# Cross-attention with a routed FFN: keys' diagonals by DMA, the shifts' split and the residual on GpSimd

**Profiler page.** The page is one execution under the profiler, slowest core; times in us unless marked ns, Lnnn a source line. Parts: engine busy times, 40 slices in busy tenths (PEclk is TensorE's granted clock), DMA queues, the critical chain, the costliest instruction groups (busy, mean ns, idle before and its releaser), DMA issues.

```text
span 305.6 us, 4615 instructions
## 1 busy us (share of the span) xinstructions
PE 281.0 (92%) x1328; PEld 206.8 (68%) x1328; DVE 194.4 (64%) x362; ACT 194.8 (64%) x307; POOL 110.0 (36%) x154
## 2 busy tenths in 40 slices
PE   0398989999998999899999999999999999999894
PEld 0254646556554676778888888888888888888673
DVE  2989999898994679358455364463553644634554
ACT  2157878778788455587665765666657666666431
POOL 2796554344260418044322332233223322330220
PEclk9999999999999999999999999999999999999999
DMA  6700000000020101365545354353453543663103
GB/s 221 276 0 1 2 1 1 2 0 0 0 70 2 34 0 32 85 223 174 179 143 164 106 177 132 120 175 117 134 175 103 156 153 120 173 239 104 34 0 139
DMA packets 16269, 30.30 MB, mean 99 GB/s; under 512 B 2144, under 2 KB 10976, under 8 KB 16128
## 3 DMA queue, kind: packets, MB, share of 16 engines
q1 hardware_dynamic: 16112, 29.89, 30.3%
q10 hardware_dynamic: 144, 0.26, 0.3%
HBM read 28.96 MB, written 1.18 MB: 99 GB/s over the span
## 4 chain that ended last, share of the span: by engine, by line
PE 77%; DVE 13%; issue 3%; ACT 3%; POOL 2%; DMA 1%; DVEq 0%; POOLq 0%; ACTq 0%
PE ps L464 28%; PE ps L434 26%; PE ps L312 6%; PE ps L342 5%; PE ps L331 4%; DVE shift L819 3%; PE ps L302 2%; PE ps L350 2%; PE ps L322 2%; DMA x_all<-x_in 1%; DVE qsplit L831 1%; DVE xn L777 1%; POOL w_lo L1132 1%; PE ps L395 1%; DVE qsplit L786 1%
## 5 line engine op out<-in xcount | busy, mean ns | idle before, releaser
L1047 DVE TENSOR_TENSOR act_lo<-act,act_hi 128x1024 fp32r<-128x1024 f32 x33 | 41.5, 1258 | 72.1 <-ACT act_hi L639 72.1
L464 PE MATMUL ps<-act_hi,w_hi 128*128 128x512 f32 x136 | 53.6, 394 | 1.3 <-DVE act_lo L1047 1.1
L464 PE MATMUL ps<-act_lo,w_hi 128*128 128x512 f32 x136 | 53.4, 392 | 0.0
L464 PE MATMUL ps<-act_hi,w_lo 128*128 128x512 f32 x136 | 53.0, 390 | 0.0
L1043 DVE TENSOR_TENSOR act<-probs,gate_bc 128x1024 f32<-128x1024 f32 x30 | 45.0, 1499 | 11.7 <-DMA gate_bc<-gate_scratch 8.5
L434 PE MATMUL ps<-xT_hi,w_hi 128*128 128x512 f32 x128 | 51.0, 398 | 0.5 <-POOL w_lo L1132 0.5
L434 PE MATMUL ps<-xT_lo,w_hi 128*128 128x512 f32 x128 | 50.7, 396 | 0.0
L434 PE MATMUL ps<-xT_hi,w_lo 128*128 128x512 f32 x128 | 50.6, 396 | 0.0
L1132 POOL TENSOR_TENSOR w_lo<-w_raw,w_hi 128x256 fp32r<-128x256 f32 x32 | 29.2, 912 | 58.9 <-ACT w_hi L609 58.9
L1137 POOL TENSOR_TENSOR w_lo<-w_raw,w_hi 128x256 fp32r<-128x256 f32 x34 | 27.0, 794 | 63.9 <-ACT w_hi L614 63.9
L819 DVE TENSOR_REDUCE shift<-ps 128x4 f32<-128x512 f32 x64 | 43.4, 682 | 6.1 <-PE ps L312 5.9
(11 more groups left out here) (123 smaller groups left out, 384.4 us busy)
## 6 DMA issues: line engine op xcount, KB each, us to landing
gate_bc<-gate_scratch SPq DMA_DIRECT2D x30, 512.0 KB, 4.0
w_raw<-w_in SPq DMA_DIRECT2D x68, 128.0 KB, 2.0
v_all<-v_in SPq DMA_DIRECT2D x1, 1024.0 KB, 9.9
krep<-gate_scratch SPq DMA_DIRECT2D x2, 512.0 KB, 5.0
out<-x_all SPq DMA_DIRECT2D x4, 256.0 KB, 2.2
x_all<-x_in SPq DMA_DIRECT2D x1, 768.0 KB, 6.2
krep<-krep_in SPq DMA_DIRECT2D x1, 768.0 KB, 7.6
krep<-krep_in ACTq DMA_DIRECT2D x1, 256.0 KB, 4.3
```

The lines of the kernel that those rows point to most:

```text
L464: last = pe.matmul(ps[:, 2 * c + h, :], w[p][:, c, :], a[p][:, toks], start=first and k == 0, stop=final and k == 2)
L1047: dve.tensor_tensor(act_lo[j % 2][:, :], act[j % 2][:, :], act_hi[j % 2][:, :].bitcast(F32), ALU.subtract) \
```

**Old kernel.**

- median of three runs: 307.69 us (307.27 to 308.34)
- the profiled execution, its span: 307.36 us, 305.6 us
- busy: PE / VectorE / ScalarE / GpSimd: 281.0 / 194.4 / 194.8 / 110.0 us
- 12 to 23 us: PE, VectorE, GpSimd busy, of 11.0: 9.24, 9.71, 10.07 us
- 34 to 44 us: PE, VectorE, GpSimd busy, of 10.0: 8.91, 9.77, 5.85 us
- 63 to 73 us: PE, VectorE, GpSimd busy, of 10.0: 9.96, 9.32, 3.68 us
- maxima L819, 64 of them: 43.4 us, 682 ns each
- filling `k_pad`, L1096, 16 of them: 16.7 us, 1047 ns each

**Computes.**

```python
x = x + xattn(layernorm(x), ctx, ctx)   # 32 query heads, 8 key heads, head width 8
x = x + ffn(layernorm(x))               # 2 shared experts and 32 routed ones, 6 chosen per token

# xattn
scores = einsum('bkgsd,bktd->bkgst', qh, kh) / sqrt(8)
out = einsum('bkgst,bktd->bkgsd', softmax(scores), vh)
# ffn: gate from sigmoid(x @ Wr.T + br), top 4 of 8 groups, top 6 experts
h = square(relu(xf @ w1.T)) @ w2.T
acc = acc + gate[:, e, None] * h
```

**Patch.**

`k_pad` is cleared once by GpSimd. For each batch and half the sync engine then issues four DMAs of 32 rows x 128 floats (16 KB) that copy the diagonal blocks out of `k_hi`, which now holds the summed terms; GpSimd no longer multiplies them in. Both parts of the shift's split and the residual add go from VectorE to GpSimd, `att` has two buffers, and the half-1 transposes of the shifted queries are issued one step later. On GpSimd the batches are written out instead of a loop, and the power of the last norm stands between the splits of the shared experts' weights.

```diff
+            def fill_keys(b):
+                chunk = [first <= b < end for first, end in KEY_PARTS].index(True)
+                for half in range(KVH):
+                    sp.wait_ge(k_terms_ready, chunk + 1)
+                    if b < 2:
+                        sp.wait_ge(k_pad_cleared, b + 1)
+                    else:
+                        sp.wait_ge(st_done, KV * (b - 2) + KV4 * (half + 1))
+                    for k in range(KV4):
+                        rows = slice(k * ROWS, (k + 1) * ROWS)
+                        sp.dma_start(k_pad[b % 2][rows, half, k, :].bitcast(F32),
+                                     k_hi[rows, b, half * P:(half + 1) * P].bitcast(F32)) \
+                          .then_inc(k_pad_filled[b % 2][half], 16)
...
             sp.dma_start(wr[:, :, :], wr_in).then_inc(wr_loaded, 16)
+            fill_keys(0)
             sp.dma_start(br[:, :], br_in.partition_broadcast(P)).then_inc(br_loaded, 16)
             sp.dma_start(fold[:, :], fold_in).then_inc(fold_loaded, 16)
+            fill_keys(1)
...
-                    pe.wait_ge(k_pad_ready, KVH * b + half + 1)
+                    pe.wait_ge(k_pad_filled[p][half], 16 * KV4 * fills)
...
-                    if back and n == 1:
-                        shifted_queries(b - 1, 1 - p, 1)
...
                     if n == 2:
                         queries(b, p, 1)
+                    if back and n == 2:
+                        shifted_queries(b - 1, 1 - p, 1)
...
# VectorE loses shift_hi, shift_lo and residual; GpSimd gets them:
+            def shifts(b, p, half):
+                heads = slice(half * (HEADS // KVH), (half + 1) * (HEADS // KVH))
+                shift_row = shift[:, :, :].rearrange("p n k -> p (n k)")
+                pool.wait_ge(s_reduced, KV * b + KV4 * (half + 1))
+                pool.tensor_copy(qsplit[p][:, heads, 3, 0].bitcast(F32R), shift_row[:, heads]).then_inc(shift_hi_ready, 1)
+                pool.wait_ge(shift_hi_ready, KVH * b + half + 1)
+                pool.tensor_tensor(qsplit[p][:, heads, 3, 1], shift_row[:, heads], qsplit[p][:, heads, 3, 0], ALU.subtract) \
+                    .then_inc(shift_ready, 1)
+            def residual(b, half):
+                cols = slice(half * P, (half + 1) * P)
+                pool.wait_ge(att_ready, KVH * b + half + 1)
+                pool.tensor_tensor(x1[:, b, cols], x_all[:, b, cols], att[half][:, :, :].rearrange("p h d -> p (h d)"), ALU.add) \
+                    .then_inc(x1_ready, 1)
...
             power_and_newton(0, slice(EARLY, B), 2, 0, ln1_ready)
-            for n in range(EARLY, len(KEY_PARTS)):
-                key_parts(n)
+            key_parts(EARLY)
+            shifts(0, 0, 0)
+            shifts(0, 0, 1)
+            key_parts(EARLY + 1)
+            shifts(1, 1, 0)
+            key_parts(EARLY + 2)
+            shifts(1, 1, 1)
...
+            for b in range(2, B):
+                p = b % 2
+                if b > 2:
+                    shifts(b - 1, 1 - p, 1)
+                    values(b, p)
...
+                if 2 < b < B - 1:
+                    queries(b + 1, 1 - p)
+                residual(b - 2, 0)
+                shifts(b, p, 0)
+                residual(b - 2, 1)
...
+            residual(B - 1, 0)
+            residual(B - 1, 1)
+            w2_lo_of(0, -2)
+            power(1, slice(B // 2, B), 4).then_inc(power_ready, 1)
+            w2_lo_of(0, -1)
             w1_lo_of(0, 0)
             w1_lo_of(0, 1)
-            power(1, slice(B // 2, B), 4).then_inc(power_ready, 1)
```

More of the change, by code:

```diff
@@ L72, in xattn_moe_kernel @@
         coef = consts[:, P:P + 1]
-        own = consts[:, P + 1:]
         fold = sb("fold", [2 * EXPERTS, EXPERTS])
@@ L97, in xattn_moe_kernel @@
         rden = sb("rden", [P, HEADS // KVH])
-        att = sb("att", [P, HEADS // KVH, HD])
+        att = [sb(f"att{n}", [P, HEADS // KVH, HD]) for n in range(KVH)]
         wr = sb("wr", [P, C, EXPERTS])
@@ L163, in xattn_moe_kernel @@
         cleared = sem("cleared")
-        k_hi_ready, k_less_ready, k_parts_ready, k_pad_ready, v_ready = (
-            sem("k_hi_ready"), sem("k_less_ready"), sem("k_parts_ready"), sem("k_pad_ready"), sem("v_ready"))
+        k_hi_ready, k_less_ready, k_terms_ready, v_ready = (
+            sem("k_hi_ready"), sem("k_less_ready"), sem("k_terms_ready"), sem("v_ready"))
+        k_pad_cleared = sem("k_pad_cleared")
+        k_pad_filled = [[sem(f"k_pad_filled{n}_{half}") for half in range(KVH)] for n in range(2)]
         q_norm_ready, q_hi_ready, q_lo_ready, q_split_ready = (sem("q_norm_ready"), sem("q_hi_ready"), sem("q_lo_ready"),
@@ L251, in gates @@
                   .then_inc(gate_bc_loaded[j % 2], 16)
-            for j in range(-SHARED, SHARED):
+            for j in range(-SHARED, 0):
+                weights1(0, j)
+                weights2(0, j)
+            for b in range(2, B):
+                fill_keys(b)
+            for j in range(SHARED):
                 weights1(0, j)
@@ L303, in queries, with scores @@
                 last.then_inc(t1_done, 1)
-            def scores(b, p, n):
+            def scores(b, p, n, fills):
                 half, g = divmod(n, GROUP)
                 if g == 0:
-                    pe.wait_ge(k_pad_ready, KVH * b + half + 1)
+                    pe.wait_ge(k_pad_filled[p][half], 16 * KV4 * fills)
                     pe.wait_ge(t1_copied, FILLS * b + half + 1)
@@ L357, in attention @@
                 for n in range(KV):
-                    scores(b, p, n)
+                    scores(b, p, n, i + step // 2 + 1)
                     if back:
@@ L585, in attention @@
                 weights_of(b - 1, range(0, 2))
-                copy_shifted(b - 1, 1 - p, 1)
                 if late:
@@ L590, in attention @@
                 copy_queries(b, p, 1)
+                copy_shifted(b - 1, 1 - p, 1)
                 weights_of(b - 1, range(3, 6))
@@ L817, in maxima @@
                 for n in ns:
+                    if n % KV4 == 0:
+                        wait_reuse(dve, shift_ready, KVH * (b - 1) + n // KV4 + 1)
                     dve.wait_ge(s_done, KV * b + n + 1)
@@ L820, in maxima @@
                                       AX_X, ALU.max, negate=True).then_inc(s_reduced, 1)
[L822 to L832, removed]
             def denominators(b, half):
@@ L842, in divide @@
                 dve.wait_ge(rden_ready, KVH * b + half + 1)
-                wait_reuse(dve, x1_ready, KVH * b + half)
-                dve.tensor_tensor(att[:, :, :], att_out[:, :, 0:HD], rden[:, :].unsqueeze(2).to_broadcast([P, HEADS // KVH, HD]),
+                wait_reuse(dve, x1_ready, KVH * (b - 1) + half + 1)
+                dve.tensor_tensor(att[half][:, :, :], att_out[:, :, 0:HD], rden[:, :].unsqueeze(2).to_broadcast([P, HEADS // KVH, HD]),
                                   ALU.mult).then_inc(att_ready, 1)
[L847 to L851, removed]
             def statistics(b):
@@ L907, in attention @@
                     maxima(b, range(n, n + 1))
[L908 to L913, removed]
+                    if late and n in (1, 2, 4, 5):
+                        half, part = divmod(n - 1, 3)
+                        (denominators, divide)[part](b - 2, half)
+                    if late and n == 7:
                         statistics(b - 2)
-                    if n == 3:
-                        shift_lo(b, p, 0)
                     if between is not None:
                         between(n)
-                shift_hi(b, p, 1)
-                shift_lo(b, p, 1)
             def finish(b, half):
@@ L925, in finish @@
                 divide(b, half)
-                residual(b, half)
             dve.wait_ge(x_loaded[1], 16)
@@ L1079, in _ @@
                 pool.memset(qsplit[n][:, :, 3, :], 0.0).then_inc(cleared, 1)
+            for n in range(2):
+                pool.memset(k_pad[n][:, :, :, :].rearrange("p h k t -> p (h k t)").bitcast(F32), 0.0).then_inc(k_pad_cleared, 1)
             def queries(b, p, groups=len(LATER)):
@@ L1155, in key_parts @@
                 pool.wait_ge(k_less_ready, n + 1)
-                pool.tensor_tensor(k_parts[:, first:end, :], k_parts[:, first:end, :], krep[:, first:end, :], ALU.add) \
-                    .then_inc(k_parts_ready, 1)
+                pool.tensor_tensor(k_hi[:, first:end, :], k_parts[:, first:end, :], krep[:, first:end, :], ALU.add) \
+                    .then_inc(k_terms_ready, 1)
             def q_lo_of(n):
@@ L1168, in _ @@
                 key_parts(b)
-                keys(b, b, b + 1)
                 if b == 0:
@@ L1175, in _ @@
             power_and_newton(0, slice(EARLY, B), 2, 0, ln1_ready)
-            for n in range(EARLY, len(KEY_PARTS)):
-                key_parts(n)
-            keys(2, 0)
+            key_parts(EARLY)
[5 more added lines that the diff above has]
+            shifts(1, 1, 1)
             values(2, 0)
@@ L1181, in _ @@
             queries(3, 1, 1)
[L1182 to L1195, removed]
+            for b in range(2, B):
```

(20 more changed lines are left out.)

**Estimate beforehand.** It took VectorE to bound the attention up to about 44 us, then TensorE's order of work, with TensorE's experts from 130 us untouched. 307.7 - 2.5 (early part) - 0.5 (steady batches) = 304.7 us, 8 times in 10 between 301.3 and 309.3.

**Outcome.** The edit cost 0.74% of the run time.

The changed kernel takes 309.43 us, the median of 9 executions (307.97 to 310.86), against 307.27 us for the kernel before (9 executions, 307.19 to 308.60). The ratio is 1.0074 with a 95% interval of 1.0055 to 1.0093, so it is slower by about 2.2 us. The prediction was 304.7 us, between 301.3 and 309.3: a gain was forecast and a loss came, and the time lies 0.1 us above the range.

The account below looks back on a forecast made before the run.

Parts of the forecast that it names:

- The stalls of VectorE: Ends of batches 0 and 2: the 16-number splits no longer hold VectorE ahead of the next maxima, saving 4.0 us.
- GpSimd's lateness: Early batches: busy GpSimd reaches the moved split only behind the second chunk of key terms, taking back 1.0 us.
- the steady turns: Steady batches: turns hardly move; VectorE's relief and later transposes may give 0.1 us in each of five, 0.5 us.
- The first fill: Start: the first fill of the keys' buffer queues behind the loads of the values, costing up to about 0.5 us.
- The steady refill: Steady batches: four issues of 0.45 us, the last landing after 2.0 us, take 3.35 us, just inside 3.5 us.
- The way to the slow side: Steady batches: refills take 4.1 us, adding 3.6 us over six; with late splits, about 310.5 us; slower overall: 0.22.
- the earlier power and the residual's hops: End of attention: power ahead of two splits gains about 0.5 us, which the residual's hops over GpSimd take back.

**Why the prediction was wrong.**

The main cause of the slower time is the fill of the keys' diagonals by 64 small DMAs. Put alone into the kernel before, it took 309.18 us against 307.31; taken out of the changed kernel, it left 307.33 of 309.43. The second cause is the new end of the attention, where GpSimd adds the last two batches' residuals and splits weights around the last norm: with the end alone put back the kernel took 307.73 us. What is left when both are undone gains: 305.85 against 307.17. Taken out one after the other the parts are -1.3 us for the moved splits, the other residuals and the later transposes, +1.5 for the end (307.33 - 305.85) and +2.1 for the fill (309.43 - 307.33). Taken the other way they come out nearly the same, so they are close to independent: the fill costs 1.9 us with the old end (307.73 - 305.85) and 1.9 alone in the kernel before, the end 1.7 us beside the fill (309.43 - 307.73).

Step by step:

- **The stalls of VectorE are worth 4.0 us, less 1.0 for GpSimd's lateness, and the steady turns 0.5 more** (a turn is the time from one batch's first score to the next one's)**.** Right in kind, too large. The splits no longer hold up the maxima (VectorE's idle time ahead of them rose from 6.1 to 24.8 us), but GpSimd reaches the first split only behind the key terms of batches 2 and 3, at 22.09 us. Without the DMA fill PE waited 1.89 us for it, and batch 1 started at 23.73 us instead of 21.68. So the early stall at the end of batch 0 wasn't saved but exchanged for a wait of 2 us, twice what was taken back for it. The gain came later, in turns of 8.9 to 9.2 us where there had been 9.3 to 10.3. Net 1.3 us in place of 3.5.
- **The first fill costs up to 0.5 us.** This step failed, and it is the one behind the main loss. It counted only the landing behind the value load, and that cost 1.45 us at the first score (the fourth DMA landed 4.06 us after its issue). It left out that 16 issues of 0.6 us hold the sync queue for 10.0 us, that the weight loads behind them go out at 20.45 instead of 5.28 us, and that ScalarE copies these weights in order ahead of batch 1's queries. With the fill alone batch 1 was 3.1 us late; with the rest of the change it was 3.9, of which 2.05 stay without the fill. With GpSimd filling batches 0 and 1 the changed kernel took 307.81 us, 1.6 less. Putting the loads ahead of the fills didn't help (308.94 us): the first score then came at 16.17 us.
- **The steady refill takes 3.35 us and fits into 3.5.** Both figures were wrong, and it was luck that they mostly cancelled. An issue took 0.59 us, not 0.45, and a refill 3.6 to 4.0 us in four of six batches and 4.5 in two, where the last DMA took 2.7 us to land; why it did isn't known. But the room was 4.7 us in the kernel before, not 3.5, as the score from which it was counted is the fifth and not the fourth. So only two turns of the changed kernel waited, and the later fills cost about 0.5 us (307.81 against 307.33 us), at the edge of the measurement. The way to the slow side that the prediction named put the loss here, at 3.6 us; 307.7 + 3.6 is 311.3, so its 310.5 us still holds 0.8 us of gain. The time came near it, but mostly through the first two fills.
- **At the end the earlier power and the residual's hops cancel.** This step failed too. The two did cancel: from the last division to the first normalisation it is 4.66 us, against 4.81 before. What was put at nothing is the work beside it. The splits of the weights that used to stand ahead of the power now run on GpSimd beside VectorE's last norm, and the four normalisations took 2.48 us instead of 1.39. PE waited for them, and the end costs 1.5 to 1.7 us. The residuals, the splits and the power were put back together, so it is the traces that single out the splits; they place about 1.0 us of the loss up to the transposes of the normalised tokens, and the rest isn't located. In most executions of the changed kernel PE's clock then fell, but the loss doesn't need that: with no DMA fill it was in 2 of 10 executions that the mean clock was as low as 0.994, and the end still cost 1.5 us.

Of the 4.7 us between 304.7 and 309.43, about 2.2 are gain that didn't come, 1.5 the end, 1.1 the first fills and 0.5 the later ones; the 307.7 us from which the sum started were 0.4 above the median of nine. With the medians of several series these agree to 0.2 us.

On the contention the Trainium skill, "SBUF — State Buffer", section "SBUF: two separate sides", says that some operations of VectorE share a pair of ports with GpSimd as an exclusive lock, which the first to start holds for its whole instruction. This case's traces agree. In the kernel before the split of 16 numbers at the end of batch 0 took 1.21 us and ended at 22.07 us, as GpSimd's addition beside it did (20.76 + 1.27 = 22.03). In the last norm of the changed kernel the operation on 4 numbers at 104.39 us took 0.66 us, against 0.16 before, and ended at 105.05, as GpSimd's split (104.30 + 0.73 = 105.03). The operation ahead of it ran beside GpSimd in both kernels, for 0.70 us in the changed one and 0.99 before. So the kind of stall that was to vanish in the early part came back in the last norm, where GpSimd's work now stands beside VectorE's.

**What to carry to other kernels.**

Count the issues, not only the bytes: a DMA that replaces a 1 us operation by four issues of 0.6 us moves the work to a queue that other loads share, and whatever stands behind it in order (here weights, then an engine that copies them ahead of something urgent) becomes late. When work moves to another engine, look twice at where that engine is already busy and at what runs beside it on an engine that it slows; a stall that is removed in one stage can return in another. And where a change has several parts, time them apart: here a gain of 1.3 us was hidden under losses of 3.6.

**What the runs showed of the hardware.**

An issue of a 16 KB DMA of 32 rows on the sync engine's queue took 0.51 to 1.43 us, median 0.59, more than those of the loads of 256 to 768 KB at the start (0.40 to 0.43), so the size doesn't set it. Its landing took 1.7 to 4.1 us from the issue, median 1.8.

PE's clock fell in the last norm of the changed kernel: it had been busy for 0.65 of the 2 us before, and then the granted clock was 0.84, 0.50 and 0.81 in three windows of 2 us. The mean granted clock of an execution was 0.994 in 7 of the 9 of the changed kernel, at or below it in 4 of 5 with the weight loads ahead of the fills, in 3 of 10 with the first two fills on GpSimd, in 2 of 10 each with all fills on GpSimd and with the end undone, and in none of the 4 with the fill alone, the 6 with fill and end undone and the 20 of the kernel before, where it was 0.997 or more. The gap alone doesn't settle it: in the profiled execution with all fills on GpSimd PE was busy for 0.59 of 2 us in the last norm (103.5 to 105.5 us), and the granted clock stayed at 1.00. The executions at 1.00 and 0.998 took 309.42 and 307.97 us, so the clock's share of the time isn't settled.

At the start the clock shows in the pace alone, as the granted clock is given as 1.00 there, for the stretch of 12 to 23 us of the kernel before too: a matmul of 512 columns every 0.43 us until 30.1 us in the changed kernel, and 0.23 us from then on; in the kernel before the fast pace began at 23.0. In the profiled executions of all six other kernels it began between 28 and 31 us, at 29.3 in the fastest of them (305.85 us). So the late pace doesn't tell these kernels apart; what it adds to the distance of each from the kernel before isn't shown. The Trainium skill, "TensorE: Matmul & The Clock Gate", section "What's actually happening", has the two levels 1.2 and 2.4 GHz for an idle and a busy engine; 512 columns at these clocks would take 0.43 and 0.21 us, an estimate from that page. The traces are near it, with 0.43 and 0.23 us.
